# A transformer decoder layer: cross attention's softmax scores computed a second time with the keys on the partitions

### Which function is being tuned?

```python
# post-norm decoder layer; x, ctx: (32, 128, 128) float32, 16 heads of width 8
def retention(x):                 # L0_attn
    scores = einsum('bhtd,bhsd->bhts', Q, K) / sqrt(8)
    ret = einsum('bhts,bhsd->bhtd', scores * Dmask[None], V)   # causal decay mask
    ln = (ret - mu) / sqrt(var + 1e-3) * ln_gamma + ln_beta
    return ln * swish(x @ Wg + bg) @ Wo + bo
def cross(Q, K, V):               # L0_xattn, K = V = ctx
    q, k, v = split(Q @ q_w.T + q_b), split(K @ k_w.T + k_b), split(V @ v_w.T + v_b)
    scores = einsum('bhqd,bhkd->bhqk', q, k) / sqrt(8)
    attn = softmax(scores, axis=-1)
    return (einsum('bhqk,bhkd->bhqd', attn, v)) @ o_w.T + o_b
def ffn(x):                       # L0_ffn: 8 experts of 512, top 2, exact gelu
    ...
x = layernorm(x + retention(x))
x = layernorm(x + cross(x, ctx, ctx))
x = layernorm(x + ffn(x))
```

### Which lines change?

The maxima are still taken from scores with queries on the partitions. Each is then split by VectorE into three parts by bfloat16 truncation (`max_part`: the upper half of the float32 word is one part, the remainder is split again). One bfloat16 product with an identity transposes the parts (`maxima_trans`), and ScalarE copies them to `mxT`. TensorE computes the scores a second time, with `kxg` stationary, so that the keys lie on the partitions, and adds to the same banks a product of the matrix `minus` (-1 in the rows of the head's three parts) with `mxT` (`scores_by_key`). ScalarE's exponential reads those banks. The subtractions on VectorE, their tile `s_sub` and the 16 transposes are gone. Beside this the masked queries `qg` are made by one GpSimd product, from one ScalarE copy of queries and keys, instead of five ScalarE copies; `qxT` and `kxg` have two buffers; the key projection moves to bank T1; and the orders of work on all engines change.

```diff
@@ -105,7 +107,8 @@
         qg = sb("qg", [D, G, S])
-        kT = sb("kT", [D, S])
+        qk_sb = sb("qk_sb", [D, 2, S])
...
@@ -139,9 +142,17 @@
-        qxT = sb("qxT", [D, S])
-        kxg = sb("kxg", [D, G, S])
-        mx = sb("mx", [S, H])
+        qxT = [sb(f"qxT{k}", [D, S]) for k in range(2)]
+        kxg = [sb(f"kxg{k}", [D, G, S]) for k in range(2)]
...
+        mx = sb("mx", [S, J, 32])
+        mx_bf = mx[:].rearrange("p j c -> p (j c)").bitcast(BF16).rearrange("p (c h) -> p c h", h=2)[:, :, 1]
+        mx_top = mx_bf.rearrange("p (j c) -> p j c", j=J)
+        mxT = sb("mxT", [128, S], BF16)
+        ident_bf = sb("ident_bf", [128, 128], BF16)
+        minus = sb("minus", [128, G, S], BF16)
         oT_x = sb("oT_x", [128, J * S])
...
@@ -218,7 +229,8 @@
         T0, T1 = bank[4], bank[5]
-        ST = (T1, T1, T0, T1)
+        ST = (T1, T0, T1, T0)
...
@@ -520,16 +536,39 @@
-            def score_trans(b, u):
-                wait(pe, x_sub, 4 * b + u + 1)
-                if u == 2:
-                    wait(pe, x_tail_ready, b)
+            def maxima_trans(b4, b3):
+                wait(pe, x_exp, 4 * upto(b4 - 1))
+                if on(b4):
+                    wait(pe, mx_parts, (PARTS - 1) * (b4 + 1))
+                if on(b3):
+                    wait(pe, ld_ctxT[b3 % 2], 16 * (b3 // 2 + 1))
+                    last = mm(T1[:, S:2 * S], W["k_w"], ctxT[b3 % 2][:], start=True, stop=True)
+                if on(b4):
+                    last = mm(T1[:, 0:S], mx_bf, ident_bf[:], start=True, stop=True)
+                last.then_inc(keys_maxima, 1)
+            def scores_by_key(b, pair, b5):
...
+                if pair == 0:
+                    wait(pe, mxT_ready, b + 1)
+                    wait(pe, kx_ready, G * upto(b + 1))
+                    wait(pe, x_tail_ready, upto(b5))
                 else:
-                    wait(pe, x_exp, 4 * b + (0, 1, 0, 2)[u])
+                    wait(pe, x_exp, 4 * b + 2)
                 for g in range(G):
-                    last = nc.tensor.transpose(ST[u][:, g * S:(g + 1) * S],
-                                               s_sub[:, u, g * S:(g + 1) * S], ident_sb[:])
-                last.then_inc(xs_trans, 1)
+                    for j in (2 * pair, 2 * pair + 1):
+                        rows_j = slice(32 * j, 32 * j + 32)
+                        mm(ST[j][:, g * S:(g + 1) * S], kxg[b % 2][rows_j, g, :], qxT[b % 2][rows_j, :],
+                           start=(g == 0), stop=False)
+                for g in range(G):
+                    for j in (2 * pair, 2 * pair + 1):
+                        rows_j = slice(32 * j, 32 * j + 32)
+                        last = mm(ST[j][:, g * S:(g + 1) * S], minus[rows_j, g, :], mxT[rows_j, :],
+                                  start=False, stop=(g == G - 1))
+                        if g == G - 1:
+                            last.then_inc(x_keys, 1)
...
@@ -572,7 +611,7 @@
                 if on(b3) or on(b6):
-                    wait(pe, qk_ready, 5 * upto(b1))
+                    wait(pe, qk_ready, upto(b1))
                     if on(b3):
...
@@ -582,8 +621,8 @@
-                if on(b4):
-                    score_trans(b4, 0)
+                if on(b3) or on(b4):
+                    maxima_trans(b4, b3)
                 if on(b5):
...
@@ -606,15 +645,15 @@
+                if on(b1):
+                    wait(pe, x_max, 4 * upto(b4))
+                    wait(pe, qk_ready, b1 + 1)
+                    wait(pe, qg_ready, b1 + 1)
+                    scores(qk_sb[:, 1, :], qg, ret_scores)
...
                     wait(pe, ret_n_ready, upto(b2))
-                    mm(MA[:, S:2 * S], W["k_w"], ctxT[b3 % 2][:], start=True, stop=True)
                     mm(MA[:, 0:S], W["q_w"], x1T[:], start=True, stop=True).then_inc(proj_x, 1)
-                if on(b1):
-                    wait(pe, x_sub, 4 * upto(b4))
-                    wait(pe, qk_ready, 5 * (b1 + 1))
-                    scores(kT, qg, ret_scores)
...
@@ -627,8 +666,7 @@
                 if on(b4):
-                    score_trans(b4, 1)
-                    score_trans(b4, 2)
+                    scores_by_key(b4, 0, b5)
                 if on(b2) or on(b5):
...
@@ -636,14 +674,14 @@
                     last.then_inc(out_proj, 1)
-                if on(b4):
-                    score_trans(b4, 3)
...
                     wait(pe, ret_raw_ready, upto(b1))
-                    wait(pe, qx_ready, 5 * (b3 + 1))
-                    scores(qxT, kxg, x_scores)
+                    wait(pe, qx_ready, b3 + 1)
+                    wait(pe, kx_ready, G * (b3 + 1))
+                    scores(qxT[b3 % 2], kxg[b3 % 2], x_scores)
+                if on(b4):
+                    scores_by_key(b4, 1, b5)
...
@@ -771,24 +810,18 @@
                         wait(act, x_pv, b4)
-                    wait(act, xs_trans, 4 * b4 + u + 1)
+                    wait(act, x_keys, 4 * b4 + u + 1)
                     act.activation(p_exp[:, u, :], ST[u][:], ACT.Exp, scale=SCALE).then_inc(x_exp, 1)
-                def query_groups(groups):
+                def key_groups(groups):
+                    if 0 in groups:
+                        wait(act, keys_maxima, b3 + 1)
+                        wait(act, x_keys, 4 * (b3 - 1))
                     for g in groups:
-                        act.activation(qg[:, g, :], MB[:, 0:S], ACT.Copy, scale=mask_cols[:, g:g + 1]).then_inc(qk_ready, 1)
-                def key_groups(groups):
-                    for g in groups:
-                        act.activation(kxg[:, g, :], MA[:, S:2 * S], ACT.Identity, scale=mask_cols[:, g:g + 1],
-                                       bias=cols_sb[:, COL_KB + g:COL_KB + g + 1]).then_inc(qx_ready, 1)
...
-                if on(b1):
-                    wait(act, proj_qk, b1 + 1)
-                    wait(act, ret_scores, 4 * b1)
-                    act.activation(kT[:], MB[:, S:2 * S], ACT.Copy).then_inc(qk_ready, 1)
-                    query_groups(range(2))
+                        act.activation(kxg[b3 % 2][:, g, :], T1[:, S:2 * S], ACT.Identity, scale=mask_cols[:, g:g + 1],
+                                       bias=cols_sb[:, COL_KB + g:COL_KB + g + 1]).then_inc(kx_ready, 1)
...
@@ -800,7 +833,9 @@
                 if on(b1):
-                    query_groups(range(2, G))
+                    wait(act, proj_qk, b1 + 1)
+                    wait(act, ret_scores, 4 * b1)
+                    act.activation(qk_sb[:].rearrange("p k s -> p (k s)"), MB[:, 0:2 * S], ACT.Copy).then_inc(qk_ready, 1)
                 if on(b6):
...
@@ -825,37 +860,38 @@
                     act.activation(ret_rstd[:], ret_ln[:], ACT.Exp, scale=-0.5).then_inc(ret_rstd_ready, 1)
+                if on(b4):
+                    wait(act, keys_maxima, b4 + 2)
+                    wait(act, x_keys, 4 * b4)
+                    act.activation(mxT[:], T1[:, 0:S], ACT.Copy).then_inc(mxT_ready, 1)
+                if on(b3):
+                    key_groups(range(G))
+                if batch(i - 2) is not None and batch(i - 2) < NB - 1:
+                    gate_pair(batch(i - 2))
+                if on(b3):
+                    wait(act, proj_x, b3 + 1)
+                    wait(act, x_keys, 4 * (b3 - 1))
+                    act.activation(qxT[b3 % 2][:], MA[:, 0:S], ACT.Identity,
+                                   bias=cols_sb[:, COL_QB:COL_QB + 1]).then_inc(qx_ready, 1)
+                if on(b2) or on(b5):
+                    wait(act, tail_trans, tails(i))
+                    act.activation(tailT[:, two, :].rearrange("p k s -> p (k s)"), MB[:, two.start * S:two.stop * S],
+                                   ACT.Copy).then_inc(tailT_ready, 1)
+                if on(b1):
+                    wait(act, ret_scores, 4 * (b1 + 1))
+                    wait(act, ret_last_ready, b1)
+                    act.activation(ret_raw[:], SC[J - 1][:], ACT.Copy).then_inc(ret_raw_ready, 1)
+                if on(b4):
+                    exps(0)
+                    exps(1)
                 if on(b1):
                     act.activation(gate_e[:], gl[:, (b1 - 6) % 8, 0:D], ACT.Exp, scale=-1.0).then_inc(gate_e_ready, 1)
-                if on(b4):
-                    exps(0)
-                if on(b1):
                     wait(act, gate_e_ready, b1 + 1)
...
                     act.activation(gate_r[b1 % 2][:], gate_l[:], ACT.Exp, scale=-1.0).then_inc(gate_r_ready, 1)
-                if batch(i - 2) is not None and batch(i - 2) < NB - 1:
-                    gate_pair(batch(i - 2))
-                if on(b3):
-                    wait(act, proj_x, b3 + 1)
-                    act.activation(qxT[:], MA[:, 0:S], ACT.Identity,
-                                   bias=cols_sb[:, COL_QB:COL_QB + 1]).then_inc(qx_ready, 1)
-                    key_groups(range(G))
-                if on(b2) or on(b5):
-                    wait(act, tail_trans, tails(i))
```

(156 more changed lines are left out.)

### What does the profiler show before the change?

How to read it: one execution, slowest core, us unless ns; L and a number is a source line. 1 busy time by engine, 2 the same in 40 slices (tenths; PEclk the granted TensorE clock), 3 DMA queues, 4 the chain that set the end, 5 groups by cost and what they waited for, 6 DMA issues and landing times. The chain is left out here.

```text
span 577.4 us, 18134 instructions
## 1 busy us (share of the span) xinstructions
PE 514.4 (89%) x5391; PEld 409.1 (71%) x5392; DVE 438.9 (76%) x1470; ACT 421.1 (73%) x1288; POOL 317.9 (55%) x497
## 2 busy tenths in 40 slices
PE   3689999989989989989989987766789999999984
PEld 2446777767767767767767765545689999999931
DVE  2548898998998998998998999664546565665425
ACT  2358999889889889889889887654636565655516
POOL 0534444446656656656656655314777787777700
PEclk9959999999999999999999999885899999999998
DMA  7354000000010010010010000011222222222174
GB/s 235 116 193 165 12 20 10 16 16 20 28 33 19 28 32 19 27 32 22 23 37 20 27 23 17 20 31 46 85 70 73 62 70 71 62 69 66 44 255 182
DMA packets 30953, 34.58 MB, mean 60 GB/s; under 512 B 5608, under 2 KB 24300, under 8 KB 30496
## 3 DMA queue, kind: packets, MB, share of 16 engines
q1 hardware_dynamic: 26496, 25.07, 14.4%
q0 software_dynamic: 4384, 8.60, 4.4%
HBM read 22.49 MB, written 11.61 MB: 59 GB/s over the span
## 5 line engine op out<-in xcount | busy, mean ns | idle before, releaser
L896 ACT ACTIVATE hT<-bank,w_cur 128x128 f32<-128x128 f32 x284 | 80.8, 373 | 58.0 <-PE bank L667 57.9
L1437 POOL DMA_INDIRECT y_by_token<-y_sb,y_ids x71 | 76.4, 1077 | 20.3 <-issue 16.4
L1044 DVE TENSOR_TENSOR y_all<-bank,mx 128x512 f32<-128x512 f32 x128 | 86.9, 680 | 0.0
L1038 DVE TENSOR_REDUCE mx<-bank 128x4 f32<-128x512 f32 x128 | 82.4, 682 | 5.7 <-PE bank L520 5.6
L667 PE MATMUL bank<-xtT,w_cur 128*128 128x128 f32 x568 | 79.9, 287 | 4.1 <-DVE xtT L1249 3.9
L667 PEld LDWEIGHTS bank<-xtT,w_cur 128*128 128x128 f32 x568 | 73.1, 201 | 4.7 <-DVE xtT L1249 4.1
L775 ACT ACTIVATE y_all<-bank 128x512 f32<-128x512 f32 x128 | 74.7, 624 | 2.1 <-PE bank L530 2.1
L676 PE MATMUL bank<-w_sb,hT 128*128 x568 | 75.4, 277 | 0.3 <-ACT hT L896 0.3
L530 PE MATMUL bank<-ident_sb,y_all 128*128 128x128 f32 x512 | 73.6, 277 | 0.2
L1034 DVE TENSOR_TENSOR y_all<-bank,y_all 128x512 f32<-128x512 f32 x96 | 61.8, 683 | 15.6 <-PE bank L520 15.6
L1379 POOL DMA_INDIRECT rows_by_expert<-row_buf,dest x64 | 63.7, 995 | 17.2 <-issue 15.8
(11 more groups left out here) (158 smaller groups left out, 1074.8 us busy)
## 6 DMA issues: line engine op xcount, KB each, us to landing
xt<-rows_by_expert SPq DMA_DIRECT2D x71, 65.0 KB, 1.8
y_all<-y_by_token SPq DMA_DIRECT2D x16, 256.0 KB, 5.7
w1b_sb<-in_w1b SPq DMA_DIRECT2D x1, 2576.0 KB, 9.0
xT<-in_x_T SPq DMA_DIRECT2D x32, 64.0 KB, 1.9
ctxT<-in_ctx_T SPq DMA_DIRECT2D x32, 64.0 KB, 2.6
w_sb<-in_w SPq DMA_DIRECT2D x1, 2048.0 KB, 7.9
out<-y_all SPq DMA_DIRECT2D x8, 256.0 KB, 2.2
x_all<-in_x SPq DMA_DIRECT2D x1, 1536.0 KB, 6.6
```

What stands on the lines that cost most here:

```text
L896: act.activation(hT[r % HSLOT][:, c, :], UP[r % USLOT][:, c * TILE:(c + 1) * TILE], ACT.Gelu, bias=w1_cur[r][:, F + c:F + c + 1]).then_inc ...
L1038: v.tensor_reduce(mx[:, G * j:G * j + G], SC[j][:].rearrange("p (g s) -> p g s", g=G), AX.X, ALU.max).then_inc(x_max, 1)
L1044: v.tensor_tensor(s_sub[:, j, :].rearrange("p (g s) -> p g s", g=G), SC[j][:].rearrange("p (g s) -> p g s", g=G), mx[:, G * j:G * j + G].u ...
L1437: g.indirect_dma_start(y_rows, bass.IndirectOffsetOnAxis(ap=y_ids[r][:, 0:1], axis=0), y_sb[r][:], None, bounds_check=NOWHERE - 1, oob_is_ ...
```

### What were the times without the change?

| | |
|---|---|
| time, median of 3 (lowest to highest) | 579.55 us (577.76 to 580.4) |
| the profiled execution, its own time | 579.16 us |
| its span in the profile | 577.4 us |
| TensorE busy | 514.4 us (89%) |
| TensorE weight loads | 409.1 us (71%) |
| VectorE busy | 438.9 us (76%) |
| ScalarE busy | 421.1 us (73%) |
| GpSimd busy | 317.9 us (55%) |

### Faster or slower?

The kernel now needs 2.1% more time.

| | before | changed |
|---|---|---|
| time, median | 579.43 us | 592.18 us (587.82 to 593.98) |
| ratio, 95% interval | | 1.021 (1.015 to 1.028) |
| the profiled execution's span | 577.4 us | 585.9 us |
| TensorE busy | 514.4 us | 534.4 us |
| VectorE busy | 438.9 us | 394.5 us |

The kernel became 2.1% slower. The two profiled executions differ by less than the medians, at least in part because TensorE's clock was at half speed for 13.7 us at the start of the one before and not there in the one after; what follows is read where the clock was full.

What follows compares the result with a forecast made beforehand. VectorE was taken to bound the attention stage; once relieved, TensorE and ScalarE, coupled, would set an item of 10.6 us instead of 11.1. 0.5 us times 32 items is 16 us, giving 563 us, range 548 to 588.

Steps and rivals of the forecast that it cites:

- list of what leaves and what comes: Attention stage, an item: VectorE 10.7 to 8.3 us, ScalarE 9.9 to 9.1, GpSimd gains 1.3, TensorE about 0.6 more.
- for the real limit: Attention stage: VectorE, busy 96.6 of 100 us, was taken as the limit, though TensorE showed 95.0.
- drains: TensorE in the attention stage: its last matmuls still count as busy while the next group waits for another engine; unsized.
- the two small sums: VectorE, an item: two tiny subtractions gained, an estimated 0.3 us in all, against four of 0.68 us lost.
- the forecast's own 0.6 us: TensorE, an item: 16 transposes (1.75 us) leave, float32 products (1.7 to 1.95) and an estimated 0.6 us of others come.
- room for one more product: GpSimd in the attention stage: gains one 128x512 product of 1.3 us and has room, at 61.2 of 100 us.
- The strongest way to the other side: TensorE: two-wide products don't overlap like four-wide, work grows over 1.5 us an item, about 600 us; slower overall 0.24.

### Why was the prediction wrong?

It forecast 563 us, faster, since VectorE, which it took for the limit, would be relieved and an item would go from 11.1 to 10.6 us; the kernel took 592.18 against 579.43 us. Its list of what leaves and what comes held; the engine that it named as the limit did not. The attention stage works through its 32 items one step each; of every four steps two also carry routing work, and the other two are called plain here.

- **The main cause: TensorE was the limit already, and the change gives it more to do than it takes away.** In a plain step TensorE lost 16 transposes, 1.88 us by their starts, and gained 2.61 us: 16 float32 score products on two of four row groups at a time (1.88 us with their ends), 16 bfloat16 products (0.64 us by their starts) and a small transpose (0.09 us). Of these 0.73 us more, 0.30 came back where two transposes moved together, and 0.10 was added by the rest. The plain step grew from 10.39 to 10.92 us. With the bfloat16 products left out it took 10.48 us, with half of ScalarE's exponentials left out 10.92, and with GpSimd's two large products left out 10.92: of these only TensorE's work moves it.

- **The step that failed: VectorE was taken "for the real limit", and TensorE's busy time was said to hold drains that would give way.** VectorE was busy for 96.6 and TensorE for 95.0 of 100 us, and the prediction settled between them by an argument, that a matmul counts as busy while its result drains. By its own numbers TensorE was busy for 95.0/9 = 10.6 us an item and got 0.6 more, 11.2, yet its sum put an item at 10.6: 0.6 us of drains had to vanish, and no row showed that they could. Over four items TensorE's busy time went from 41.47 to 44.20 us, or 11.05 an item. With about 1 us an item taken from VectorE in the kernel before, the plain step went from 10.39 to 10.34 us. With four more transposes on TensorE, 0.44 us, it went to 10.78. The drains are there, but TensorE's own order pays for them too; they are not room that a faster VectorE opens. What could close up was 0.30 us in a plain step, and it did.

- **TensorE's and ScalarE's sizes were near, VectorE's was not.** TensorE's work was forecast to grow by 0.6 us and grew by 0.73; ScalarE was to shed 0.8 us an item and shed 0.64. VectorE was to fall by 2.4 us an item, and its busy time fell by 1.3, from 10.42 to 9.08: a subtraction was priced at its duration of 0.68 us, where the next instruction began 0.60 us after its start, and the two small sums took 0.66 us, some of them beside GpSimd's products, instead of 0.3; the rest of the gap was not traced. With the forecast's own 0.6 us and TensorE as the limit a plain step would have come out 0.3 to 0.6 us longer, so slower. The item was taken as 11.1 us, by counting 36 instructions in 100 us; from start to start it was 43.36/4 = 10.84.

- **What VectorE's relief was worth.** Two items in four carry routing work, and there VectorE did hold TensorE back: four items took 1.80 us more than four plain steps before (43.36 less 4 times 10.39) and 1.00 us more after (44.68 less 4 times 10.92). About 0.40 us of either can be TensorE's own routing products: without GpSimd's large products, with TensorE busy for 99.91 of 100 us, four items still took 0.40 us more than four plain steps. So the relief gave 0.80 us in four items, 6.4 us in the kernel, against TensorE's 4 times 0.53, 17 us. The net is 10.6 us, of 12.7 measured.

- **Collisions of VectorE and GpSimd, which the prediction did not think of, cost time in both kernels.** It said that GpSimd had room for one more product, by its share of 61.2 in 100 us. But a small VectorE sum with two SBUF inputs can stand still while a GpSimd product runs. Before, it was a routing sum of 128x4, 1.14 us long, with a wait of 0.40 us of TensorE behind it once in four items. With four transposes added in the kernel before, the same sum fell elsewhere and took 0.16 us, and that wait was gone. In the changed kernel the router's sum took 1.10 us and 0.18 before, and the last part of the maxima, for which TensorE waits, 1.0 us at times, with a wait of 0.38 us once in four items. With GpSimd's two large products left out, four items took 44.08 us instead of 44.68, and TensorE was busy for 99.91 of 100 us. That is 4.8 us of the changed kernel. How much of the 12.7 us it explains stays open, since GpSimd's product was not left out of the kernel before, which had a wait of that size too. The Trainium skill, SBUF — State Buffer, "Who interferes with whom", says that a VectorE instruction with two SBUF inputs contends with a GpSimd instruction that reads SBUF, and that issue order decides which of the two blocks; the traces agree: of two such instructions in a row, 0.18 us each elsewhere, the second met the product's start and ended with the product, 1.0 us long.

- **The strongest way to the other side missed its mechanism.** It was that two-wide products would not overlap. They did: 16 took 0.99 and 0.89 us in two groups, 1.88 us, within the forecast's 1.7 to 1.95 and half of what 16 full-array products take, which start 0.22 to 0.23 us apart. The time came out slower with the work sized nearly right.

- **Changes between packed and full products cost too.** A group of four-wide scores held TensorE for 1.07 us where a full-array product followed and for 0.98 us where another product on row groups did; the change puts one more packed stretch between full ones. The Trainium skill, TensorEngine Tiling (Array Packing), "Key Properties", says that a change of tiling mode drains the engine; the trace agrees, with 0.09 us for this change.

Left open: how much of the 2.1 us that the steps of the stage do not explain lies in the clock. TensorE's granted clock over the span was 0.952 to 0.969 in the changed kernel's executions, 587.82 us at 0.969 and 593.82 at 0.952. In the profiled executions the time behind the last item's `x1n` was 209.6 us before and 211.6 after, with the granted clock between 400 and 450 us at 0.90 and 0.83 of full speed.

### What carries over to other kernels?

When two engines both look full, measure which one moves the step: read the start-to-start time of a plain step and of its loaded neighbours, and add or take a known piece of work on each engine. A change that buys relief for one full engine with work on another is worth at most what the steps bound by the first are longer than the rest, here under 1.80 us in four items, and costs the new work in every step. A product moved to GpSimd also counts against a VectorE instruction with two SBUF inputs that falls beside it, and a change of timing alone can bring such a meeting about or end it: look for the same small instruction at 0.2 us in one trace and 1.1 in the other.

### What did the runs show of the hardware?

- A VectorE sum of two SBUF tiles of 128x32 took 0.18 us alone and 1.10 us beside a GpSimd product of 1.28 us. One of 128x4 took 1.14 us beside such a product in the kernel before, and 0.16 us in the same kernel with four transposes more, where the two no longer met.
- Float32 products of 128 columns on two row groups, eight in a group, started 0.89 us before the next packed group; eight bfloat16 ones behind them took 0.32 us by their starts, but leaving them out saved 0.22 us a group.
- Leaving a packed mode for full-array products added 0.09 us.
